# Attention B: GpSimd's squares in other blocks, two of them after the last signs

### What is the reference?

```python
# per head, S = 2048 keys, cosines of unit vectors q, k
cos = jnp.einsum('bhsd,bhtd->bhst', q, k)
g_dist = jnp.arccos(jnp.clip(cos, -1.0 + EPS, 1.0 - EPS))
attn_score = (1.0 + g_dist) ** (-2 - 1.2)
n_r, n_c = jnp.sum(attn_score, axis=-1), jnp.sum(attn_score, axis=-2)
k_tilde = (n_r ** -1.0)[..., :, None] * attn_score * (n_c ** -1.0)[..., None, :]
probs = k_tilde / jnp.maximum(jnp.sum(k_tilde, axis=-1, keepdims=True), 1e-12)
out = jnp.einsum('bhst,bhtd->bhsd', probs, v)
```

### Which lines change?

GpSimd's columns of a head are counted through, 0 to 32767. Before, square p covers the 4096 columns of pair p and waits for the signs of that pair. Now there are ten squares. Eight of 3072 columns: number k waits for the signs of pairs 0 to k. Then two of 4096 columns (24576 to 28671 and 28672 to 32767), that wait for the signs of the last pair. The root of pair p waits for the first square with which all its columns are done: numbers 2, 3, 4, 6, 7, 8, 9, 10 for the eight pairs. The semaphore now counts squares. All other work and its order stay.

```diff
             n_runs, n_bank_parts = len(runs), len(bank_parts)
+            beside_clips, pair_cols = 3 * T // 2, 2 * T
+            early = [(k * beside_clips, (k + 1) * beside_clips) for k in range(PAIRS)]
+            squares = early + [(c, c + pair_cols) for c in range(PAIRS * beside_clips, NT * T, pair_cols)]
+            squares_of = [next(k + 1 for k, (_, c1) in enumerate(squares) if c1 >= (p + 1) * pair_cols) for p in range(PAIRS)]
...
                         for h in range(1, H):
-                            for p in range(PAIRS):
-
-                                pool.wait_ge(neg_ready, h * NT + 2 * p + 2)
-                                nc.gpsimd.tensor_tensor(flat(2 * p, 2 * p + 1), flat(2 * p, 2 * p + 1), flat(2 * p, 2 * p + 1),
-                                                        ALU.mult).then_inc(squared, 2)
+                            for k, (c0, c1) in enumerate(squares):
+
+                                pool.wait_ge(neg_ready, h * NT + 2 * min(k + 1, PAIRS))
+                                cols = flat(0, NT - 1)[:, c0:c1]
+                                nc.gpsimd.tensor_tensor(cols, cols, cols, ALU.mult).then_inc(squared, 1)
...
                             if head > 0:
 
-                                act.wait_ge(squared, (head - 1) * NT + 2 * p + 2)
+                                act.wait_ge(squared, (head - 1) * len(squares) + squares_of[p])
```

### What did one profiled run look like?

One profiled execution on the slowest core, in us unless ns is written; L12 is line 12 of the kernel. 1 busy time (PEld: TensorE's weight loads), 2 busy tenths in 40 slices (PEclk: granted clock), 3 DMA queues, 4 the chain that ended last, 5 costly groups with the idle time before them and its releaser, 6 DMA issues. The chain is left out here.

```text
span 3240.7 us, 30049 instructions; the slowest of 8 cores (3202.5 to 3240.7 us)
## 1 busy us (share of the span) xinstructions
PE 2363.4 (73%) x10980; PEld 891.1 (27%) x10980; DVE 2688.6 (83%) x3249; ACT 2354.2 (73%) x2086; POOL 891.1 (27%) x244
## 2 busy tenths in 40 slices
PE   4699999989537666776667766667666776767766
PEld 3233333354321222222222222222222222222223
DVE  3767677356549999999999999999999999999953
ACT  1156566710128898988989889898898989989891
POOL 0100000000010335263352633526235162451600
PEclk8688899989766888888888888888888788887887
DMA  2000000000120000000000000000000000000001
GB/s 65 24 11 16 11 16 14 4 30 1 34 74 4 10 10 1 10 1 10 10 1 10 1 10 10 1 10 1 10 10 1 10 1 10 10 1 1 0 1 38
DMA packets 28242, 39.77 MB, mean 12 GB/s; under 512 B 5824, under 2 KB 23104, under 8 KB 28096
## 3 DMA queue, kind: packets, MB, share of 16 engines
q1 hardware_dynamic: 28096, 37.86, 4.2%
HBM read 27.68 MB, written 9.96 MB: 12 GB/s over the span
## 5 line engine op out<-in xcount | busy, mean ns | idle before, releaser
L1416 POOL TENSOR_TENSOR ab_f<-ab_f 128x4096 f32<-128x4096 f32 x120 | 841.5, 7013 | 1281.7 <-DVE ab_neg L1341 1281.7
L1335 DVE TENSOR_SCALAR ab_f<-ab_psC 128x1024 f32<-128x1024 f32 (+1 forms) x614 | 601.4, 1035 | 77.7 <-PE ab_psC L1241 58.2
L1270 PE MATMUL ab_psX<-ab_f,ab_per_right 128*128 128x512 f32 x768 | 470.7, 698 | 207.7 <-ACT ab_f L1446 207.5
L1351 DVE TENSOR_TENSOR ab_f<-ab_psC,ab_f 128x1024 f32<-128x1024 f32 (+1 forms) x615 | 590.4, 1036 | 4.8 <-PE ab_psC L1245 4.1
L1241 PE MATMUL ab_psC<-ab_qs,ab_ks 97*128 97x512 bf16 (+1 forms) x1024 | 406.0, 438 | 220.0 <-DVE ab_f L1335 142.9
L1241 PE MATMUL ab_psC<-X 97*128 97x512 bf16 (+1 forms) x1024 | 397.0, 427 | 179.2 <-DVE ab_f L1335 138.7
L1455 ACT ACTIVATE ab_f<-ab_f 128x2048 f32<-128x2048 f32 x256 | 488.5, 1908 | 1.0
L1341 DVE TENSOR_SCALAR ab_neg<-ab_f 128x4096 uint8<-128x4096 f32 x128 | 483.3, 3776 | 1.4 <-issue 0.5
L430 DVE TENSOR_REDUCE aa_pmax<-aa_ps 128x1 f32<-128x512 f32 (+3 forms) x640 | 359.0, 606 | 122.4 <-PE aa_ps L550 74.1
L1432 ACT ACTIVATE ab_f<-ab_f 128x4096 f32<-128x4096 f32 x128 | 451.4, 3604 | 0.4
L1464 ACT ACTIVATE ab_f<-ab_f 128x4096 f32<-128x4096 f32 x128 | 450.8, 3603 | 1.0 <-DVE ab_f L1351 0.9
(11 more groups left out here) (187 smaller groups left out, 2115.0 us busy)
## 6 DMA issues: line engine op xcount, KB each, us to landing
f_ew<-in_expert_w SPq DMA_DIRECT2D x4, 1024.0 KB
aa_q<-parts_a_q SPq DMA_DIRECT2D x32, 96.0 KB
aa_k<-parts_a_k SPq DMA_DIRECT2D x32, 96.0 KB
parts_b_q<-pb_part SPq DMA_DIRECT2D x24, 128.0 KB
parts_b_k<-pb_part SPq DMA_DIRECT2D x24, 128.0 KB
X<-in_x SPq DMA_DIRECT2D x4, 512.0 KB, 8.4
parts_a_q<-pa_part SPq DMA_DIRECT2D x24, 64.0 KB, 2.0
parts_a_k<-pa_part SPq DMA_DIRECT2D x24, 64.0 KB, 2.0
```

Source lines behind the costliest of these rows:

```text
L1270: nc.tensor.matmul(psX[k % 2][:], per_right[:], f[:, i, c:c + BANK], start=True, stop=False)
L1335: last = nc.vector.tensor_scalar(place_of(n)[:, a:b, :], cosine, CLIP, -CLIP, ALU.min, ALU.max)
L1351: last = nc.vector.tensor_tensor(place_of(n)[:, a:b, :], numerator, place_of(n)[:, a:b, :], ALU.mult)
L1416: nc.gpsimd.tensor_tensor(flat(2 * p, 2 * p + 1), flat(2 * p, 2 * p + 1), flat(2 * p, 2 * p + 1), ALU.mult).then_inc(squared, 2)
```

### How long did it take before?

| | before |
|---|---|
| time, median of 3 (lowest to highest) | 3245.72 us (3240.78 to 3309.42) |
| the profiled execution, its time and its span | 3242.65 us, 3240.7 us |
| spans of the eight cores | 3202.5 to 3240.7 us |
| VectorE busy | 2688.6 us (83%) |
| TensorE matmuls busy | 2363.4 us (73%) |
| ScalarE busy | 2354.2 us (73%) |
| GpSimd busy | 891.1 us (27%), 841.5 of them in 120 squares |

### What did the forecast say?

The prediction took GpSimd's squares plus VectorE's signs to bound each pair in Attention B. Per head, 12.3 - 3 (late squares) - 4 (short waits) = 5.2 us, in 15 heads 78 us: 3168 us, range 3115 to 3215 us.

### Did it help?

Faster: a run takes 4.1% less time than it did.

The changed kernel takes 3109.22 us (median of 4, 3107.56 to 3131.36) against 3243.25 us before: ratio 0.9593, with a 95% interval of 0.9567 to 0.9619. On a second chip it took 3102.47 us against 3245.25 us, ratio 0.9618 (0.9502 to 0.9733).

What follows compares the result with a forecast made beforehand.

Steps and rivals of the forecast that it cites:

- this mechanism: Attention B's pair loop: signs end about 2.2 us after GpSimd's square, so each pair takes 7.01 + 2.29 = 9.30 us.
- 12.3 us a head: Attention B: with 3072 columns a pair takes 7.55 us instead of 9.30; seven such gaps a head give back 12.3 us.
- about 4 us of ScalarE's wait: End of each head: last square ends 19.3 us after the last signs, eighth root could start about 15.5 us after them.
- VectorE's lead: Each head's late squares: VectorE's lead hides one of the about 4 us they cost, leaving 3 us.
- short waits: Pair loop: ScalarE, TensorE and VectorE all have about 7 to 7.6 us a pair; short waits add up to another 4 us.
- a ceiling on the gain: Attention B: ScalarE waits 13.4 us a head for TensorE's half angles and can't win more than that.

### Why was the prediction wrong about the size?

**The main cause.** GpSimd's square and VectorE's signs don't run at the same time: whichever comes second waits for the instruction in flight, and this wait is counted as busy time (VectorE's fell by 156 us with the same 3249 instructions). Before, a square of 7.01 us outlasted the 5.2 us of VectorE's clips and small work, so each pair cost 7.01 + 2.30 = 9.31 us; now it costs 5.31 + 2.23 = 7.54. What shows it is the kernel before with each square cut into four instructions, every column still squared behind its own pair: its head took 127.97 us, where the kernel before takes 135.53 and the changed one 126.81, and its ratio was 0.9611 against the change's 0.9618 on the same chip. The prediction had this mechanism right, from signs that took 2.29 us beside an idle GpSimd and 4.43 and 4.60 beside a busy one.

**What the pairs give back.** Forecast 12.3 us a head, measured 11.9 (65.15 to 53.22 us). This held.

**What the late squares cost.** The forecast was that about 4 us of ScalarE's wait would appear in the roots, and that VectorE's lead would hide one. ScalarE waits 3.5 us, and leaving the two late squares out shortened the head by 3.72 us. Nothing is hidden, since in the changed kernel ScalarE is what the head waits for: it stops only those 3.5 us and about 2 us for TensorE in 126.8. A small miss, with some luck in it: the forecast let the roots begin 9 us before the last signs end and gave no working for that. In the kernel before they begin 12.0 us before (2101.09 against 2113.07), which would have made the term 6.6 us; in the changed kernel it came out at 8.9 us (2025.20 against 2034.11).

**The step that failed.** The prediction took off another 4 us a head, for "short waits" that "now add up where the wait for GpSimd hid them", because all three engines had 7 to 7.6 us of work a pair. They did not add up. Six of the seven gaps are 7.53 or 7.54 us, exactly square plus signs, and only one is longer, by 0.5 us. TensorE did not have that much work either: 5.6 us a pair in the changed kernel (40.4 us busy in 54), against 7.2 for ScalarE and 7.4 for VectorE. And a wait that was there already went away. Before, ScalarE waited 13.4 us a head for TensorE's half angles, which the prediction used only as a ceiling on the gain. But TensorE takes its work in order, and its cosines wait for the clips that empty the banks, and the clips came late because the signs waited. The waits of TensorE within the pair loop of one head, kernel before (2047 to 2113 us):

```profile
PE ab_psC L1241 <- DVE ab_f L1335: 17.0, 15, 3.7
```

and after (1980 to 2034 us; columns: total us, times, longest):

```profile
PE ab_psC L1245 <- DVE ab_f L1339: 10.3, 16, 2.4
```

With the signs' wait gone, TensorE's wait for the clips fell, and ScalarE's wait for TensorE fell to about 2 us. Across all the kernels that were run, ScalarE's wait for TensorE follows the gap between squares, though only signs or squares were edited (means of 13 whole heads):

| kernel | gap, us | ScalarE waits for TensorE, us a head | ScalarE waits for squares | head less these waits |
|---|---|---|---|---|
| before, two-input signs | 11.44 | 30.4 | 0 | 122.1 |
| before | 9.31 | 13.8 | 0 | 121.7 |
| squares of 3584, one late | 8.39 | 6.0 | 0 | 121.4 |
| before, squares cut into four | 7.60 | 2.7 | 4.1 | 121.2 |
| changed, squares of 3072, two late | 7.53 | 2.1 | 3.5 | 121.2 |
| squares of 3072, none late | 7.53 | 2.1 | 0 | 121.0 |
| squares of 2048, none late | 7.16 | 0.6 | 0 | 120.6 |

So for the most part it was one wait, seen from three engines, and was taken away once. Not all of it: 2.8 of the 13.8 us before lie in the 12 us ahead of the head's first square, where no GpSimd square runs and TensorE's granted clock was 0.66 to 0.83; in the changed kernel that clock is 0.87 to 1.00 and this part is 0. The handing on from engine to engine is read from the program's order and these rows; no run isolated it, nor the clock's part in it.

**The sum.** In us a head: forecast 12.3 - 3 - 4 = 5.2 (5.25 before rounding), or 3168 us. Measured 11.9 for the pairs, less 3.7 for the late squares, plus 0.5 elsewhere (without the late squares the part outside the gaps is 69.9 us against 70.4): 8.7, times 15 is 131 us. With the 4 us term at zero the forecast's own sum would have been 12.3 - 3 = 9.3 us a head, or 3106 us. The measured 3109 us is close to that in part because two small misses, 0.4 us in the pairs and 0.7 us in the late squares, stand against those 0.5 us.

**Is 3072 the right width?** Squares of 3584 columns with one late square give a head of 127.4 us against 126.8. They cost 5.5 us more in the gaps and 4.9 us less outside them. Seen from ScalarE, no root waits for a square, which saves 3.5 us, but the wait for TensorE is 6.0 us in place of 2.1. Between these two widths what the gaps give is nearly balanced by what comes late; nothing in between was run.

The Trainium skill, page "SBUF — State Buffer", section "SBUF: two separate sides", states this rule: GpSimd and VectorE share a pair of SBUF ports under a lock that is held for a whole instruction, against a VectorE instruction in a two-port mode, or with two SBUF inputs where GpSimd's instruction reads SBUF. The traces agree as far as they show it: signs that meet a square end 2.1 us after it, whatever its width, two-input signs 4.3 us after it, and the clips and tangents, which read PSUM, never wait; the mode in which the one-input signs run is in no trace. By that rule the expectation that two-input signs would pass a square was wrong before it ran.

### What carries over to other kernels?

Where VectorE and GpSimd work on SBUF side by side, look at the durations of one VectorE instruction with and without GpSimd running: if it always ends a fixed time after GpSimd's instruction, that is a wait, though the profile books it as busy. Then shorten the single GpSimd instruction before moving any work: four instructions in place of one gave here 7.6 of the 8.7 us a head that the new distribution gave. And before taking off new waits in a forecast, follow the old ones back: a wait of ScalarE for TensorE may be the very wait that the change removes, and engines with nearly equal loads per step (here 7.2 and 7.4 us) need not lose time to each other.

### What did the runs show of the hardware that was not expected?

- A two-input VectorE instruction of half the speed (4.42 us alone) waits for GpSimd as the fast one does: the distance between squares went from 9.31 to 11.44 us, the kernel to 1.079 times.
- The wait goes both ways, and the profile counts it as busy on both engines. A GpSimd square of 1024 columns takes 1.89 us, and up to 3.95 us where signs of 2.2 us came ahead of it.
- A square costs 3.60, 5.31, 6.16 and 7.01 us for 2048, 3072, 3584 and 4096 columns: 1.706 us per 1024 columns and 0.19 us fixed. So by these figures cutting it in four costs GpSimd only about 0.6 us a pair, beside its waits for the signs.
